# Last batch's chain ahead of the other batch's last layers, matmuls in TensorE's pauses, final result scaled by VectorE and stored in halves

### What is the reference?

```python
def mamba(x):                       # x: (16, 512, 128)
    xz = layernorm(x) * norm_w + norm_b
    x_ssm, z = split(xz @ W_in)     # 256 each
    x_conv = silu(causal_conv4(x_ssm) + conv_b)
    dt_low, B, C = split(x_conv @ W_x)          # 64, 16, 16
    delta = softplus(dt_low @ W_dt + b_dt)
    # for each of 256 channels and 16 states, over 512 steps:
    #   h = exp(delta * A) * h + delta * B * x_conv ;  y = sum(h * C)
    return x + ((y + x_conv * D) * silu(z)) @ W_out

def ffn(x):                         # ternary weights, a scale per output
    h = silu(lin(x, w1, s1)) * lin(x, w2, s2)   # 128 -> 512
    h = gelu(lin(h, h1, hs1))                   # 512 -> 512
    h = gelu(lin(h, h2, hs2))                   # 512 -> 512
    return lin(h, w3, s3)                       # 512 -> 128

x = x + layernorm(mamba(layernorm(x)))
x = x + layernorm(ffn(layernorm(x)))
```

### Which lines change?

In TensorE's `tail`, the last chunk of the third layer of batch 14 and its last layer go behind the output projection of batch 15, and `keep_clock` issues fp32 matmuls, whose result nobody reads, ahead of and behind the turn of batch 15's rows. VectorE and GpSimd do the stages of batch 15 up to x2 before the final norm of batch 14; ScalarE does the final scaling of batch 14 behind `upper_rows` of batch 15. The last batch's x2 is kept in `xh`. Its first layers write four banks in turn (two pairs), and its second layer has other banks. VectorE makes result * rstd + x2 of the last batch, ScalarE adds the shift, and each half is stored once it is there. Ranges of units written out one by one, and calls that did nothing and are gone, are left out below.

```diff
+        spread = [y_ps[...], du_ps[:, :], work[0][:, :], work[1][:, :]]
+        spread_up = [work[2][:, :], work[3][:, :], b_ps[:, 0, :], b_ps[:, 1, :]]
...
         def up_banks(s, ahead, o):
-            return (work[0], work[1]) if s.last(ahead) and o % 2 else (work[2], work[3])
+            return spread_up[2:] if s.last(ahead) and o % 2 else spread_up[:2]
...
             def store_out(s, ahead):
+                if s.last(ahead):
+                    for half in range(2):
+                        sp.wait_ge(yn_ready, (s.i + ahead) * TT + 2 * half + 2)
+                        rows = slice(2 * half, 2 * half + 2)
+                        sp.dma_start(batch_of(out_of, s, ahead)[:, rows, :], out_t[:, rows, :]).then_inc(out_stored, 16)
...
             def finish(s, ahead):                      # ScalarE
+                if s.last(ahead):
+                    act.wait_ge(rstd_done["fin"], (b + 1) * ROOT_STEPS["fin"])
+                    for t in range(TT):
+                        act.wait_ge(scaled_ready, t + 1)
+                        nc.scalar.activation(out_t[:, t, :], out_t[:, t, :], ACT.Identity, bias=shift["fin"][:, t:t + 1]).then_inc(yn_ready, 1)
...
# ScalarE, tail
                 gated_rows(s, -1, 0)
-                second_gelus(s, -2, range(2, 4))
+                second_gelus(s, -2, [2])
                 gated_rows(s, -1, 1)
-                finish(s, -2)
+                second_gelus(s, -2, [3])
                 o1_normed(s, -1)
                 upper_rows(s, -1)
+                finish(s, -2)
                 gates(s, -1, ...)
# GpSimd, tail
-                root(s, -2, "fin", yn_ready)
                 root(s, -1, "o1", o1n_ready)
-                add_x2(s, -2)
                 add_x(s, -1)
                 root(s, -1, "x2", xf_ready)
                 x2_normed(s, -1)
+                root(s, -2, "fin", yn_ready)
+                add_x2(s, -2)
                 lower_first_gelus(s, -1, range(0, 4))
                 root(s, -1, "fin", yn_ready)
-                add_x2(s, -1)
# VectorE
+            def scaled_result(s, ahead):
+                dve.wait_ge(rstd_done["fin"], b * ROOT_STEPS["fin"] + 2)
+                dve.wait_ge(out_stored, b * 16)
+                dve.wait_ge(x2_ready, b + 1)
+                for t in range(TT):
+                    nc.vector.scalar_tensor_tensor(out_t[:, t, :], y_ps[:, t, :], rstd["fin"][:, t:t + 1], x2_of(s, ahead)[:, t, :],
+                                                   ALU.mult, ALU.add).then_inc(scaled_ready, 1)
...
                 add_residual(s, -1)
-                result_stats(s, -2)
                 o1_stats(s, -1)
                 x2_stats(s, -1)
+                result_stats(s, -2)
                 lower_rows(s, -1)
...
                 result_stats(s, -1)
+                scaled_result(s, -1)
# TensorE
+                def keep_clock(times):
+                    pe.wait_ge(input_ready, unit_of(BATCH, 0) * PAIR)
+                    for _ in range(times):
+                        mm(du_ps[:, :], ident[:, :], h1[:, 0, :], start=True, stop=True)
...
                 units(s, -1, [14])
-                third_layer(s, -2, [3])
                 units(s, -1, [15])
-                last_layer(s, -2)
                 gated_turn(s, -1, 1)
                 project_out(s, -1)
+                third_layer(s, -2, [3])
+                last_layer(s, -2)
+                keep_clock(5)
                 turn_rows(s, -1)
-                first_layers(s, -1, range(0, 2))
+                keep_clock(2)
+                first_layers(s, -1, [0])
+                first_layers(s, -1, [1])
+                second_parts(s, -1, [0])
                 first_layers(s, -1, [2])
-                second_parts(s, -1, [0])
+                second_parts(s, -1, [1])
                 first_layers(s, -1, [3])
-                second_parts(s, -1, [1])
                 second_parts(s, -1, [2])
                 second_parts(s, -1, [3])
```

More of the change, by code:

```diff
@@ L218, in unit_of, with x2_of @@
             return b * UNITS + u
+        def x2_of(s, ahead):
+            return xh if s.last(ahead) else x2
         def up_banks(s, ahead, o):
-            return (work[0], work[1]) if s.last(ahead) and o % 2 else (work[2], work[3])
+            return spread_up[2:] if s.last(ahead) and o % 2 else spread_up[:2]
         def second_bank(s, ahead, o):
@@ L226, in third_bank @@
         def third_bank(s, ahead, o):
-            return work[o] if s.last(ahead) else work[0]
+            return spread_up[o] if s.last(ahead) else work[0]
         def result_bank(s, ahead):
@@ L276, in store_out @@
             def store_out(s, ahead):
-                if s.has(ahead):
+                if s.last(ahead):
[3 more added lines that the diff above has]
+                        sp.dma_start(batch_of(out_of, s, ahead)[:, rows, :], out_t[:, rows, :]).then_inc(out_stored, 16)
+                elif s.has(ahead):
                     sp.wait_ge(out_ready, s.i + ahead + 1)
@@ L568, in finish @@
             def finish(s, ahead):
-                if s.has(ahead):
+                if s.last(ahead):
+                    b = s.i + ahead
+                    act.wait_ge(rstd_done["fin"], (b + 1) * ROOT_STEPS["fin"])
+                    for t in range(TT):
+                        act.wait_ge(scaled_ready, t + 1)
+                        nc.scalar.activation(out_t[:, t, :], out_t[:, t, :], ACT.Identity, bias=shift["fin"][:, t:t + 1]).then_inc(yn_ready, 1)
+                elif s.has(ahead):
                     b = s.i + ahead
@@ L770, in tail @@
                 normed_rows(s, -1)
-                decays(s, -2, range(4, 9))
+                decays(s, -2, [4])
+                decays(s, -2, [5])
+                decays(s, -2, [6])
+                decays(s, -2, [7])
+                decays(s, -2, [8])
                 x_conv_silu(s, -1, 0)
@@ L775, in tail @@
                 o1_normed(s, -3)
-                z_silus(s, -1, range(0, 2))
+                z_silus(s, -1, [0])
+                z_silus(s, -1, [1])
                 exp_table()
-                decays(s, -2, range(9, 11))
+                decays(s, -2, [9])
+                decays(s, -2, [10])
                 copy_x_dbl(s, -1)
@@ L784, in tail @@
                 softplus_logs(s, -1, 0)
-                gates(s, -3, range(0, 4))
+                gates(s, -3, [0])
+                gates(s, -3, [1])
+                gates(s, -3, [2])
+                gates(s, -3, [3])
                 exp_table()
-                decays(s, -2, range(12, 16))
-                first_gelus(s, -3, range(0, 2))
+                decays(s, -2, [12])
+                decays(s, -2, [13])
+                decays(s, -2, [14])
+                decays(s, -2, [15])
+                first_gelus(s, -3, [0])
+                first_gelus(s, -3, [1])
                 exp_table()
-                decays(s, -1, range(0, 2))
-                first_gelus(s, -3, range(2, 4))
+                decays(s, -1, [0])
+                decays(s, -1, [1])
+                first_gelus(s, -3, [2])
+                first_gelus(s, -3, [3])
                 exp_table()
@@ L798, in tail @@
                 gated_rows(s, -2, 0)
[L799 removed]
+                second_gelus(s, -3, [2])
+                second_gelus(s, -3, [3])
                 exp_table()
@@ L803, in tail @@
                 gated_rows(s, -2, 1)
-                decays(s, -1, range(4, 9))
+                decays(s, -1, [4])
+                decays(s, -1, [5])
+                decays(s, -1, [6])
+                decays(s, -1, [7])
+                decays(s, -1, [8])
                 finish(s, -3)
                 o1_normed(s, -2)
-                decays(s, -1, range(9, 12))
+                decays(s, -1, [9])
+                decays(s, -1, [10])
+                decays(s, -1, [11])
                 copy_du(s, -1, 1)
                 upper_rows(s, -2)
-                gates(s, -2, range(0, 4))
+                gates(s, -2, [0])
+                gates(s, -2, [1])
+                gates(s, -2, [2])
+                gates(s, -2, [3])
                 exp_table()
-                decays(s, -1, range(12, 16))
-                first_gelus(s, -2, range(0, 4))
-                second_gelus(s, -2, range(0, 2))
+                decays(s, -1, [12])
+                decays(s, -1, [13])
+                decays(s, -1, [14])
+                decays(s, -1, [15])
+                first_gelus(s, -2, [0])
+                first_gelus(s, -2, [1])
+                first_gelus(s, -2, [2])
+                first_gelus(s, -2, [3])
+                second_gelus(s, -2, [0])
+                second_gelus(s, -2, [1])
                 gated_rows(s, -1, 0)
-                second_gelus(s, -2, range(2, 4))
+                second_gelus(s, -2, [2])
                 gated_rows(s, -1, 1)
-                finish(s, -2)
+                second_gelus(s, -2, [3])
                 o1_normed(s, -1)
                 upper_rows(s, -1)
-                gates(s, -1, range(0, 4))
-                first_gelus(s, -1, range(0, 4))
```

(126 more changed lines are left out.)

111 lines of the change are left out of this document (21 added, 90 removed).

### Where does the old version spend its time?

The page is one execution under the profiler, slowest core; times in us unless marked ns, Lnnn a source line. Parts: engine busy times, 40 slices in busy tenths (PEclk is TensorE's granted clock), DMA queues, the critical chain, the costliest instruction groups (busy, mean ns, idle before and its releaser), DMA issues. The chain is left out here.

```text
span 1228.8 us, 18010 instructions
## 1 busy us (share of the span) xinstructions
PE 1048.5 (85%) x5180; PEld 723.5 (59%) x5180; DVE 1088.4 (89%) x1740; ACT 945.5 (77%) x1420; POOL 1014.6 (83%) x920
## 2 busy tenths in 40 slices
PE   7557798988979898997989799898979899795947
PEld 4345575665747566574756566575746657574634
DVE  1899999999999999999999999999999999898720
ACT  4764788888878789887888888787888988784423
POOL 3687888988889898888989888898889888787622
PEclk9667999999999999999999999999999999996979
DMA  6807061441608053250806244170705326080000
GB/s 206 282 16 278 11 246 49 164 140 56 236 11 288 15 193 109 91 201 12 291 11 229 75 135 168 36 256 12 279 24 182 121 71 212 11 283 18 1 9 10
DMA packets 64516, 154.73 MB, mean 126 GB/s; under 512 B 4912, under 2 KB 30320, under 8 KB 64112
## 3 DMA queue, kind: packets, MB, share of 16 engines
q1 hardware_dynamic: 64416, 153.56, 37.0%
HBM read 148.30 MB, written 6.82 MB: 126 GB/s over the span
## 5 line engine op out<-in xcount | busy, mean ns | idle before, releaser
L845 POOL TENSOR_TENSOR state<-state,bc_wide 128x1024 f32<-128x1024 f32 x256 | 601.3, 2369 | 19.5 <-DVE state L1194 19.5
L1194 DVE TENSOR_TENSOR_SCAN state<-decay,b_in 128x512 f32<-128x512 f32 x512 | 594.2, 1202 | 0.0
L408 ACT ACTIVATE decay<-delta,a_neg 128x512 f32<-128x512 f32 x512 | 326.0, 711 | 16.5 <-DVE state L1194 8.9
L1189 DVE TENSOR_TENSOR b_in<-du_rows,bc_wide 128x512 f32<-128x512 f32 x512 | 327.3, 685 | 3.9 <-DMA bc_wide<-bc_rows 3.9
L1473 PE MATMUL y<-ident,state 128*128 128x128 f32 x2048 | 280.4, 285 | 53.4 <-POOL state L845 52.2
L1473 PEld LDWEIGHTS y<-ident,state 128*128 128x128 f32 x2048 | 244.7, 147 | 126.5 <-POOL state L845 79.1
L1491 PE MATMUL work<-hid_a,h 128*128 128x512 f32 x480 | 211.0, 592 | 0.0
L1491 PEld LDWEIGHTS work<-hid_a,h 128*128 128x128 f32 x480 | 88.9, 190 | 100.4 <-issue 100.4
L1561 PE MATMUL work<-xn_t,w_conv 128*128 128x512 f32 x256 | 114.8, 601 | 0.9 <-ACT xn_t L427 0.9
L970 POOL TENSOR_TENSOR hid_b_lo<-whole,hid_b_hi 128x512 fp32r<-128x512 f32 x64 | 81.2, 1274 | 41.1 <-ACT hid_b_hi L546 28.8
L528 ACT ACTIVATE whole<-work,s 128x512 f32<-128x512 f32 x64 | 44.0, 688 | 88.2 <-PE work L1507 87.7
(11 more groups left out here) (125 smaller groups left out, 1534.0 us busy)
## 6 DMA issues: line engine op xcount, KB each, us to landing
bc_wide<-bc_rows SPq DMA_DIRECT2D x128, 1024.0 KB, 9.4
xh<-in_x SPq DMA_DIRECT2D x16, 256.0 KB, 5.9
x_res<-in_x SPq DMA_DIRECT2D x16, 256.0 KB, 2.7
out<-out_t SPq DMA_DIRECT2D x16, 256.0 KB, 5.7
h<-in_h SPq DMA_DIRECT2D x1, 1024.0 KB, 7.0
h_r<-h_raw SPq DMA_DIRECT2D x1, 1024.0 KB, 7.9
bc_rows<-dbl SPq DMA_DIRECT2D x16, 64.0 KB, 1.6
decay<-in_conv_w SPq DMA_DIRECT2D x1, 512.0 KB, 3.4
```

Source lines behind the costliest of these rows:

```text
L408: nc.scalar.activation(decay[:, unit_of(b, u) % A_SLOTS, k, :], delta[:, c, :], ACT.Exp, scale=a_neg[:, c, n:n + 1]).then_inc(decay_ready, 1)
L845: nc.gpsimd.tensor_tensor(state[:, slot, :, :], state[:, slot, :, :], bc_wide[:, g, 1, :, :], ALU.mult).then_inc(prod_ready, 1)
L1189: nc.vector.tensor_tensor(b_ps[:, k, :], du_ps[:, :], bc_wide[:, g, 0, k, :], ALU.mult).then_inc(input_ready, 1)
L1194: nc.vector.tensor_tensor_scan(state[:, slot, k, :], decay[:, whole_unit % A_SLOTS, k, :], b_ps[:, k, :], 0.0, ALU.mult, ALU.add).then_inc ...
```

### How fast was the old version?

| what | value |
|---|---|
| median of three runs | 1229.87 us |
| the profiled execution | 1230.76 us |
| its span | 1228.8 us |
| busy: TensorE, VectorE, GpSimd, ScalarE | 1048.5, 1088.4, 1014.6, 945.5 us |
| last unit of batch 15 added into y, from | 1163.93 us |
| output projection of batch 15 starts, takes | 1169.84 us, 2.05 us |
| normed o1 of batch 15 (ScalarE) starts | 1177.79 us |
| turn of the normed rows of batch 15 starts | 1185.91 us |
| TensorE busy in 1170 to 1180, 1180 to 1190 | 1.89 us, 2.59 us |
| granted TensorE clock there | 0.81, 0.50 |
| granted clock in 1190 to 1200, 1200 to 1210 | 0.84, 1.00 |
| last layer of batch 15 ends, by the chain of waits | 1219.9 us |

### What was predicted before the run?

It took the chain behind batch 15's last unit as paid in full, the 1160 us before unchanged. Terms 6.3 + 2.3 - 1.9 + 0.2 + 1.0 gave about 7.9 us less: 1222.0 us, between 1219.4 and 1225.2.

### What happened to the run time?

The edit saved 0.66% of the run time.

| | before | changed |
|---|---|---|
| median of six runs each | 1229.86 us | 1221.92 us |
| lowest to highest | 1228.13 to 1230.91 | 1219.67 to 1223.33 |
| profiled execution, its span | 1230.76, 1228.8 | 1222.79, 1220.9 |

The ratio is 0.9934, with a 95% interval from 0.9924 to 0.9944: 7.9 us faster, by the interval 6.9 to 9.3 us.

The account below looks back on a forecast made before the run.

Parts of the forecast that it names:

- main cause: Last batch's chain, up to its rows' turn: batch 14's work moved out, 6.3 us earlier, 4.3 TensorE, about 2.0 VectorE and GpSimd.
- The price of the moved final scaling: Ahead of the second layer: ScalarE's scaling and table load delay the first gate about 2 us, TensorE stands, 1.9 us back.
- The clock, the step that failed: First layers of batch 15: added matmuls fill most of the pause, so full clock there, 2.3 us less.
- the pair: First layers to second layer: 2.3 us gained by full clock, 1.9 us given back to the late gate.
- The end, mis-sized: End of the last batch: scaling without the shift, no GpSimd addition, half the store behind the last piece, 1.0 us.
- its own first term: End of the last batch: GpSimd's last addition, 1.30 us, is gone, counted within the 1.0 us for the end.
- at the turn: Turn of batch 15's rows: a faster turn, 0.2 us gained.

### Why was the prediction right, and what missed in it?

The time was forecast at 1222.0 us and measured at 1221.92. The direction and its main cause were right; two terms were not, and part of the agreement comes from errors that cancel.

**The main cause.** What stood in the last batch's chain without belonging to it was moved out of it. The forecast gave 6.3 us up to the turn of the last batch's rows: 4.3 on TensorE (a third-layer chunk ahead of the last unit and the other batch's last layer, 3.84 us, ahead of the turn of the gated rows) and 2.0 on VectorE and GpSimd (the other batch's final statistics and root). The traces have 4.3 and 1.8. With TensorE's order put back (and one copy on ScalarE with it), the second layer started 28.14 us instead of 23.84 us after the last product, so these 4.3 us are shown; the kernel took 1226.23 us, 4.3 us more than the changed one, though the clock of its one trace did not fall and that trace was only 2.6 us longer behind the last product. The 1.8 us of VectorE's and GpSimd's order are read from the two traces and were not undone alone. The moved layer gave nothing back: it fits where TensorE waits for the norms, and the stretch from the normed o1 to the turn is 8.1 us in both traces.

**The price of the moved final scaling, right by itself.** It was forecast that ScalarE would do the final scaling of the other batch (1.50 us) and then its table load (1.28 us) ahead of the first gate, and that TensorE would stand 1.9 us for it. It stood 2.09 us. With the scaling moved behind the first two gates, the pause was 0.31 us, the second layer started 1.8 us sooner after the last unit, and the kernel took 1219.51 us. On the load, the Trainium skill ("ScalarE: Activation LUTs", What ACT_TABLE_LOAD costs) says that a switch of sets is a load of about 1283 ns with a drain of about 1380 ns. The load agrees at 1.28 us; the activation behind it started 0.02 us after its end (1183.27), and the load 0.02 us after the end of the scaling, so no such drain shows here.

**The clock, the step that failed.** "So I expect full clock there: 2.3 us less in the layers." The clock in the first layers was 1.00 as said, but nothing came of it, and the stretch from the first layers to the end of the last layer grew by 1.9 us instead of shrinking by 0.4. Without the fall it would have been 31.6 us (the trace with two more matmuls) against 31.4 before and 33.3 measured, so the first reason below is worth 0.6 us of the miss and the second 1.7.

- First, the low clock of the first layers costs nothing in the new order. Without the added matmuls, the first two chunks ran at 0.50 and the second layer started 23.84 us after the last unit, against 23.80 with them: the gate on ScalarE came last either way. The forecast counted the same microseconds as a gain of the clock and as a loss to the gate, where only the later of the two sets the start. A net gain of 0.4 us was forecast from the pair, and there was none.
- Second, the clock fell in the second layer, in all three traces of kernels that had TensorE's new order, all seven added matmuls and, ahead of that layer, a pause of 2.1 us (two of the changed kernel, one with the end undone). It cost 1.7 us: 29.1 us instead of 27.4 from the start of the second layer to the end of the last. With the pause filled by two more matmuls, or shortened to 0.31 us, the clock stayed at 1.00. With the same pause of 2.10 us but TensorE's order put back and twelve matmuls behind the output projection, it stayed at 1.00 as well. So the traces tie the fall to the pause, and the pause did not always bring it; whether the work ahead (about 12 us without a gap there, 8.1 us in the changed kernel) or the moment of the pause prevented it in that one trace is open. The price stands in the traces alone: the two kernels without added matmuls and with two more, whose clock did not fall behind the pause, were timed at 1222.42 and 1221.55 us against 1221.92. The Trainium skill ("TensorE: Matmul & The Clock Gate", Part 1) says that the activity monitor runs free of the kernel, so that a transition comes at a different point from run to run. The traces agree that the point differs: the same fall came 1.3 us after work had come back in one trace of the changed kernel, and 0.1 us before it came back in another.

**The end, mis-sized.** VectorE's scaling, the dropped addition and the half stores were put at 1.0 us and are worth 2.1: from the end of the last layer to the end of the span it is 6.8 us instead of 8.9, and 8.9 again in the trace with this part alone undone. The timed runs of that kernel were 4.4 us slower than those of the changed one, and 2.3 of these stay unexplained. The dropped addition with its hand-over takes 1.34 us, more than the whole forecast, so the forecast was too low by its own first term. Besides, ScalarE's last piece ends 0.2 us sooner after the end of GpSimd's power, and the span ends 2.2 us after ScalarE's last piece with the last 128 KB, where with 256 KB it ended 2.7 us after GpSimd's addition.

**What made the sum come out.** By the stretches of the two first traces the change is worth 6.8 us: 6.1 up to the normed o1 (forecast 6.3), 0.5 at the turn (0.2), 1.9 lost in the layers (0.4 gained) and 2.1 at the end (1.0). The remaining 1.2 us of that pair lie ahead of anything that was changed; 0.9 of them arise in a stretch where the clock came back 3.4 us sooner in one execution. The timed interval, 6.9 to 9.3 us, lies just above the 6.8. So the size of the gain is settled to about a microsecond and not better, and the fit to 0.1 us is luck.

### What carries over to other kernels?

In the last batch of a software pipeline, look at each engine's queue for work of another batch that stands ahead of the chain; here moving a layer of 3.84 us and a third-layer chunk gained 4.3 us, and TensorE had room for them further down, where it waits anyway. Where a clock and a wait end at the same instruction, take the later one, not the sum. Matmuls that only keep the clock are first to be tried in the last pause before the long dense stretch: the seven put into the earlier pauses gained nothing that could be seen, and with two more in that last pause the clock stayed at 1.00 in the one trace taken; the two alone were not tried. Better still was to take the pause away: with the scaling behind two gates the kernel was the fastest of all, 1219.51 us.

### What did the runs show of the hardware?

The clock can fall while TensorE is fully busy: in the windows from 1187 to 1189 it was busy all the time at 0.50, after the pause had ended at 1184.95. And the place where the clock comes back differs between executions of the same order of work: near 1124.8 and 1126.2 in the two traces of the changed kernel, near 1128.3 in the one before. The same two traces of the changed kernel were already 1.1 us apart at a table load near 126 us (126.53 and 125.46). Eleven runs of this kernel spread from 1219.67 to 1223.75 us; how much of that either difference makes is not shown.
